# Two fp16 halves of the queries side by side in DRAM, stored by one transfer instead of two

**Profiler page.** How to read it: one execution, slowest core, us unless ns; L and a number is a source line. 1 busy time by engine, 2 the same in 40 slices (tenths; PEclk the granted TensorE clock), 3 DMA queues, 4 the chain that set the end, 5 groups by cost and what they waited for, 6 DMA issues and landing times.

```text
span 2986.9 us, 101830 instructions
## 1 busy us (share of the span) xinstructions
PE 2862.4 (96%) x26610; PEld 1135.1 (38%) x26610; DVE 2523.0 (84%) x2535; ACT 2370.3 (79%) x4498; POOL 1015.1 (34%) x2872
## 2 busy tenths in 40 slices
PE   6789999999999999999999999999999999899998
PEld 3412333333333333333333333333333333288887
DVE  5499999999999999999999999999999999421111
ACT  4338999999999999999999999999999999812222
POOL 1113333333333333333333333333333333324443
PEclk9969999999999999999999999999999999999999
DMA  6412333333333332333332333333333333265564
GB/s 200 130 28 61 63 63 63 63 61 61 63 63 63 61 62 62 63 63 63 64 64 63 63 63 63 63 63 63 63 63 63 63 63 63 63 232 206 200 203 147
DMA packets 315807, 250.84 MB, mean 84 GB/s; under 512 B 250098, under 2 KB 291320, under 8 KB 297592
## 3 DMA queue, kind: packets, MB, share of 16 engines
q1 hardware_dynamic: 308122, 234.10, 32.7%
q0 software_dynamic: 7648, 16.29, 1.8%
HBM read 186.77 MB, written 31.24 MB: 73 GB/s over the span
## 4 chain that ended last, share of the span: by engine, by line
PE 91%; DVE 3%; issue 2%; SPq 2%; DMA 1%; POOL 0%; ACT 0%; POOLq 0%; DVEq 0%; ACTq 0%
PE pv L549 38%; PE st L522 36%; PE ring L632 5%; PE st L643 5%; PE ring L531 3%; DVE chunk_max L835 2%; SPq L325 1%; PE ring L608 1%; PE st L465 1%; SPq L331 1%; DVE stats L774 0%; DMA b_sb<-b 0%; PE st L621 0%; DMA wide<-o_rows 0%; PE ring L475 0%
## 5 line engine op out<-in xcount | busy, mean ns | idle before, releaser
L835 DVE TENSOR_REDUCE chunk_max<-ring 128x1 f32<-128x1024 f32 x2048 | 2377.0, 1218 | 29.3 <-PE ring L531 12.9
L714 ACT ACTIVATE big<-st 128x512 f32<-128x512 f32 x4096 | 2184.6, 599 | 257.3 <-PE st L522 184.0
L549 PE MATMUL pv<-big,v_unit 128*32 128x256 f32 x16384 | 1284.9, 391 | 32.3 <-ACT pv_sb L707 31.8
L531 PE MATMUL ring<-keys,queries 48*128 48x512 f16 x4096 | 1279.6, 386 | 14.3 <-DVE chunk_max L835 12.5
L522 PE MATMUL st<-queries,keys 51*128 51x512 f16 x4096 | 1268.2, 381 | 11.8 <-issue 11.2
L522 PEld LDWEIGHTS st<-queries,keys 51*128 51x128 f16 x4096 | 333.2, 93 | 989.5 <-issue 884.6
L549 PEld LDWEIGHTS pv<-big,v_unit 128*32 128x32 f32 x16384 | 339.7, 108 | 618.0 <-issue 608.0
L1011 POOL TENSOR_TENSOR o_pairs<-o_in 128x256 f32<-128x256 f32 x128 | 93.5, 731 | 863.5 <-DMA o_in<-pv_sb 863.5
L531 PEld LDWEIGHTS ring<-keys,queries 48*128 48x128 f16 x4096 | 342.1, 93 | 94.5 <-issue 48.6
L734 ACT ACTIVATE big<-ring,b_sb 128x256 f32<-128x256 f32 x184 | 77.1, 471 | 242.1 <-PE ring L632 242.1
L632 PE MATMUL ring<-v_unit,v_all 128*128 128x256 f32 x736 | 162.8, 379 | 1.3 <-DMA b_sb<-b 0.8
(11 more groups left out here) (101 smaller groups left out, 948.8 us busy)
## 6 DMA issues: line engine op xcount, KB each, us to landing
keys<-k_parts SPq DMA_DIRECT2D x256, 256.0 KB
v_all<-w SPq DMA_DIRECT2D x46, 1024.0 KB, 6.9
keys<-k_parts SPq DMA_DIRECT2D x256, 128.0 KB
o_in<-pv_sb SPq DMA_DIRECT2D x1024, 32.0 KB
queries<-max_parts SPq DMA_DIRECT2D x384, 1.0 KB
x_sb<-x SPq DMA_DIRECT2D x4, 1024.0 KB, 9.8
xn_rows<-wide SPq DMA_DIRECT2D x4, 1024.0 KB, 4.6
q_parts<-wide SPq DMA_DIRECT2D x32, 128.0 KB
```

Source lines behind the costliest of these rows:

```text
L531: ins = nc.tensor.matmul(ring[:, c % 2, half, :], queries[0:SPLIT_ROWS, t, qt * P:(qt + 1) * P], keys[0:SPLIT_ROWS, t, kc * KCHUNK + half ...
L549: last = nc.tensor.matmul(pv[c:c + VCOL, lo:hi], v_unit[:, t, j, :], probs[:, j % PBUFS, lo:hi], start=(j < 4 and lo == 0), stop=(j >= KT ...
L714: nc.scalar.activation(probs[:, j % PBUFS, :], st[:, j % STBUFS, :], ACT.Exp, scale=0.25).then_inc(st_taken, 1)
L835: nc.vector.tensor_reduce(chunk_max[:, t, c // NKC, c % NKC:c % NKC + 1], ring[:, c % 2, :, :].rearrange("p a b -> p (a b)"), axis=X_AXIS, ...
```

**Timings so far.**

| | before |
|---|---|
| time, median of 3 runs | 2990.14 us (2989.12 to 2992.44) |
| the profiled execution, its own time | 2988.69 us |
| its span in the profile | 2986.9 us |
| PE, DVE, ACT, POOL busy, share of the span | 96%, 84%, 79%, 34% |
| share of line 325 and line 331 (SyncE's queue) in the chain that ended last | 1% and 1% |
| 50 to 110 us: PE, ACT, DVE, POOL busy | 47.12, 34.92, 16.63, 13.65 us of 60.00 |
| 50 to 110 us: granted TensorE clock, DMA share, moved | 1.00, 0.50, 156 GB/s |

**Computes.**

```python
def attn(x, Wqkv, bqkv, Wout, bout):            # x (1, 4096, 256), H = 16, HD = 16
    qkv = (x @ Wqkv + bqkv).reshape(b, s, H, 3 * HD)
    q, k, v = (qkv[..., :HD], qkv[..., HD:2 * HD], qkv[..., 2 * HD:])
    scores = jnp.einsum('bqhd,bkhd->bhqk', q, k) / jnp.sqrt(jnp.float32(HD))
    out = jnp.einsum('bhqk,bkhd->bqhd', jax.nn.softmax(scores, axis=-1), v).reshape(b, s, e)
    return out @ Wout + bout

def ffn(x, wr, br, w1, b1, w2, b2):             # 8 experts, 256 -> 1024 -> 256
    expert_id = jnp.argmax(jnp.einsum('bsh,he->bse', x, wr) + br, axis=-1)
    h = jax.nn.gelu(jnp.einsum('bsh,ehf->ebsf', x, w1) + b1[:, None, None, :], approximate=False)
    y = jnp.einsum('ebsf,efh->ebsh', h, w2) + b2[:, None, None, :]
    return jnp.einsum('ebsh,bse->bsh', y, jax.nn.one_hot(expert_id, E))

xn = layernorm(x)
return x + attn(xn, ...) + ffn(xn, ...)
```

**Patch.** The DRAM tensors of the queries, in both orders, have the part as their outermost index instead of the second. So heads and dimensions of one part run through at one stride, and both parts of an item are stored by one transfer of 256 KB in place of two of 128 KB. The waits for these stores count half as many completions. The keys keep their layout and their two transfers. The loads of the queries address the new layout with the same rows and the same number of transfers.

```diff
+STORES = (1, 1, PARTS, PARTS)
-        q_parts = nc.dram_tensor("q_parts", (H, PARTS, D, S), F16).ap()
+        q_parts = nc.dram_tensor("q_parts", (PARTS, H, D, S), F16).ap()
-        q_tiles = nc.dram_tensor("q_tiles", (H, PARTS, D, S), F16).ap()
+        q_tiles = nc.dram_tensor("q_tiles", (PARTS, H, D, S), F16).ap()
...
+            def store_queries(dst, src, nc_, mt, signal):
+                sp.dma_start(dst[:, 8 * mt:8 * mt + 8, :, bass.ds(nc_ * 512, 512)].rearrange("a h d s -> (h d) a s"),
+                             src[:, mt, :, :]).then_inc(signal, 16)
+
             def store_parts(nc_, mt):
-                dst = (q_parts, q_parts, k_parts, k_parts)[mt]
-                h0 = 8 * (mt % 2)
                 wait_alone(sp, part2_ready, 4 * nc_ + mt + 1, sp_turns)
-                for part in range(PARTS):
-                    sp.dma_start(dst[h0:h0 + 8, part, :, bass.ds(nc_ * 512, 512)],
-                                 qk_stage[:, mt, part, :]).then_inc(stored[mt], 16)
+                if mt < 2:
+                    store_queries(q_parts, qk_stage, nc_, mt, stored[mt])
+                else:
+                    for part in range(PARTS):
+                        sp.dma_start(k_parts[8 * mt - 16:8 * mt - 8, part, :, bass.ds(nc_ * 512, 512)],
+                                     qk_stage[:, mt, part, :]).then_inc(stored[mt], 16)
 
             def store_tiles(nc_, mt):
                 wait_alone(sp, q_turned, 2 * nc_ + mt + 1, sp_turns)
-                for part in range(PARTS):
-                    sp.dma_start(q_tiles[8 * mt:8 * mt + 8, part, :, bass.ds(nc_ * 512, 512)],
-                                 q_turn[:, mt, part, :]).then_inc(turn_stored[mt], 16)
+                store_queries(q_tiles, q_turn, nc_, mt, turn_stored[mt])
...
-                q_src = (q_parts if row else q_tiles)[bass.ds(head, 1), :, :, bass.ds(block_no * QB, QB)]
+                q_src = (q_parts if row else q_tiles)[:, bass.ds(head, 1), :, bass.ds(block_no * QB, QB)]
...
-                wait(act, stored[mt], DMA * PARTS * c)
+                wait(act, stored[mt], DMA * STORES[mt] * c)
...
-                wait_alone(pool, turn_stored[mt], DMA * PARTS * c, pool_turns)
+                wait_alone(pool, turn_stored[mt], DMA * c, pool_turns)
```

More of the change, by code:

```diff
@@ L339, in _ @@
             for n in range(4):
-                wait(sp, stored[n], S // 512 * PARTS * DMA)
+                wait(sp, stored[n], S // 512 * STORES[n] * DMA)
             for n in range(2):
-                wait(sp, turn_stored[n], S // 512 * PARTS * DMA)
+                wait(sp, turn_stored[n], S // 512 * DMA)
             def load_unit(u, t, row, signal):
@@ L354, in load_unit @@
                 sp.dma_start(queries[row:row + 2 * D, t, :],
-                             q_src[:, 0:1, :, :].rearrange("h a d s -> (h a) d s").to_broadcast([2, D, QB])).then_inc(signal, 16)
+                             q_src[0:1, :, :, :].rearrange("a h d s -> (a h) d s").to_broadcast([2, D, QB])).then_inc(signal, 16)
                 sp.dma_start(queries[row + 2 * D:row + 3 * D, t, :],
-                             q_src[:, 1:2, :, :].rearrange("h a d s -> (h a d) s")).then_inc(signal, 16)
+                             q_src[1:2, :, :, :].rearrange("a h d s -> (a h d) s")).then_inc(signal, 16)
             for u in range(2):
```

**Forecast.** TensorE bounds the whole span, but SyncE's queue of issues bounds the stage of queries and keys. Saving 2.7 us in each of six rounds, 16 us off 2990.1 with a little lost, gives 2975 us, between 2970 and 2983.

**Effect.** The edit saved 0.67% of the run time.

| | before | after |
|---|---|---|
| time, median | 2990.27 us (4 runs) | 2970.64 us (4 runs, 2968.22 to 2972.72) |
| ratio, 95% interval | | 0.9933 [0.9916, 0.9950] |
| span of the profiled execution | 2986.9 us | 2966.4 us |
| round of the stage of queries and keys | 10.1 us | 6.8 to 6.9 us |

What follows compares the result with a forecast made beforehand.

Steps and rivals of the forecast that it cites:

- Where the stage acts: Stage of queries and keys: what it loses the end loses; values and attention behind it move forward as a whole.
- The price of a merged issue: SyncE's queue: one merged issue costs what one of 128 KB costs, so half the query issues' time, 3.05 us a round, goes.
- The new limit: Stage of queries and keys: SyncE's round falls to about 7.1 us, TensorE's 7.16 limits; 7.4 with waits, gaining 2.7 a round.
- six of the eight rounds: Stage of queries and keys: the first two rounds are held little by old stores, so six count: 16 us.
- A little lost on the way: Whole kernel: 2990.1 less 16, with a small unspecified loss, gives 2975 us.
- The other side: Query stores: merged issue costs twice 0.61 us, round stays 10.1, ScalarE copy waits 0.6 longer; about 2993 us; slower given 0.03.

**Why the prediction was right, and what it mis-sized.**

**The main cause.** Before the change SyncE's queue issued 12 stores of 128 KB in each of 8 rounds, one behind the other, and needed 10.1 us for it, while TensorE had about 7 us of work in a round. In these rounds the queue waited for nobody, and the issues kept their price (keys: 0.606 to 0.607 us). The change makes the queue's work in a round so short that it now waits for VectorE, and TensorE becomes the limit of the stage (128 matmuls without a stop, 55.04 us, or 6.88 a round). Two runs show that it is the queue's time: with four tiny issues a round added to the changed kernel, and 1 KB more to carry, the round rose to 8.56 us and the time by 13.9 us to 2984.5; and with the new layout but still two transfers per item, 12 issues a round, the round was the sum of its issues and gaps, 8.21 us, and the time 2979.4 us.

**Where the stage acts: right.** The prediction said that what the stage loses the end loses, and that the values and the attention move forward as a whole. The values resume 18.2 us earlier, and attention's first long chain begins 19.6 us earlier; the median fell by 19.6 us, from 2990.3 to 2970.6.

**The price of a merged issue: the sign right, the size off.** It was taken as that of one old issue, so that half of the query issues' time, 3.05 us a round, is saved. The query issues of a round fell from 6.11 us (3.23 and 2.88) to 2.10 (1.07 and 1.03), a saving of 4.0, since a merged issue of 256 KB takes 0.39 us where an old one of 128 KB took 0.61. For the old pattern the assumption held: merged, but with the heads kept outermost, an issue of 256 KB took 0.62 us. That it fell to 0.39 is due to the layout and not to the merging: two separate transfers of 128 KB in the new layout take 0.33 to 0.35 us each, and with them alone the kernel gained 11.2 us, against 19.6 for layout and merging together. In the new layout one stride runs through heads and dimensions. Whether an issue gets cheaper by the pattern's missing level or by the number of DMA engines that it goes to, the runs don't separate. The keys' four issues, untouched, spread from 2.86 to about 3.45 us a round, but each costs nearly the same (median 0.621 us after 0.607): most of the rest lies between them, in part waits for VectorE, which cost nothing where TensorE is the limit.

**The new limit: right, a little too high.** 7.16 us of matmuls and 7.4 with waits were forecast for a round; it was 6.88, with next to none. The gain per round was then 3.2 us and not 2.7. The forecast counted six of the eight rounds as held by the queue; that makes 19.4 us and not 16, where the stage itself gave 18.2. This term did most to put the time at the lower edge of the range, 2970.6 in 2970 to 2983, and not at 2975.

**"A little lost on the way": wrong.** Instead the values gave 1.4 us more: they took 26.06 us and not 27.48. Before, TensorE stopped for 6.55 us ahead of them, and the granted clock was 0.50 (1.2 GHz) from 110.9 to 117.7 us, that is in the first 2.8 us of the values, which at half the clock are worth about 1.4 us (an estimate); after, the stop was 0.42 us and the clock stayed at 1.00 (2.4 GHz).

**What the prediction did not see.** The old stores kept only half of the DMA engines busy: share 0.50 and 154 GB/s through the round, against 1.02 and 346 GB/s while the new query stores run. This was a second limit below the queue's. With one transfer per item but the 8 heads still outermost, so that the share stays at 0.53, the round stopped at 8.5 us and the time at 2980.3 us, though the queue issued only 8 transfers: half of the gain. Issues stretched to as much as 1.445 us there, and the chain waited 5.56 us for a store to land, where in the changed kernel such a store landed within 3.3. Most query issues there cost what the forecast had assumed (0.62 us), and its reasoning, which counted issues alone, would have given about 7.2 us. That the forecast reached the right limit was in part luck: the change spreads the stores as well as merging them.

**The other side did not come.** A merged issue at twice 0.61 us and a later landing would have given 2993 us. An issue's time does not follow its bytes here: 0.62 us for 256 KB and 0.61 for 128 KB with the heads outermost, as the old trace had suggested with 0.365 us for 1024 KB.

The Trainium skill, page "DMA: Bandwidth & Descriptors", in its section that issuing engines are not separate DMA queues, calls the sequencer's time to start a DMA usually small relative to the DMA itself. Here one issue took 0.61 us, and 12 of them with their gaps filled a round of 10.1 us, so the sum was not small; the measurement decides.

**What to carry to other kernels.**

Add up the issues of a queue in one round of a loop, gaps included, and set them beside the busiest engine's round: where the queue is longer, each issue that merging saves is worth its time, until the next limit is reached. Look at the pattern as well as at the count, since here a layout in which one long stride runs over all rows made an issue cheaper and kept all DMA engines busy. Merging with the heads kept outermost, or the new layout without merging, gave a little over half of the gain; only both together made TensorE the limit. And a DMA share that stays flat at about half through a stage of back-to-back stores may be a limit that is full, not one that is half free; whether it holds the round is told by issues that stretch and stores that land late.

**What the runs showed of the hardware that was not expected.**

- Issues from one queue differed by pattern more than by size: 0.236 us for one row of 256 bytes, 0.351 for 128 rows of 1 KB at one stride, 0.390 for 256 such rows, 0.61 for 128 rows of 1 KB as 8 x 16, 0.62 for 128 rows of 2 KB as 8 x 16.
- Stores with 8 outermost showed no share above 0.53 over any of these rounds: 154 GB/s at 0.50 with rows of 1 KB while the queue was the limit, 188 GB/s at 0.53 where two thirds of the bytes went in rows of 2 KB. Stores with 128 outermost reached 346 GB/s over two us.
- Where the share stood at 0.53 and the queue issued 256 KB at a time, the issues behind stretched, from 0.625 us to as much as 1.445.
